# Other slots for the small products, the routing and the dispatch in an attention and expert kernel

### What is the reference?

```python
# x: 8 batches x 512 tokens x 128, f32; 16 heads of 8
z = layernorm(x)                              # zT, then qv: queries and values
xw = einsum('bhtd,hde->bhte', z_h, w_att_val)
att = softmax(einsum('bhte,bhse->bhts', xw, z_h) / sqrt(8))
o = einsum('bhts,bhsd->bhtd', att, v_h)       # avT, oT
x = x + o @ out_w.T + out_b                   # out
y = layernorm(x)                              # yT
logits = relu(y @ rw1 + rb1) @ rw2 + rb2      # hid (4 parts), logT, logit
vals, ids = top_k(logits, 2); probs = softmax(vals)
pos = cumsum(one_hot(ids)) - 1                # rank: place of a token at its expert
disp = zeros(8, 512, 128).at[ids, min(pos, 511)].add(y * (pos < 512))
eo = relu(disp @ ew1 + eb1) @ ew2 + eb2
x = x + sum over both choices of eo[ids, pos] * probs * (pos < 512)
```

### What does the change do?

- The table of small products is laid out anew: each even slot of each batch holds one, so that `avT`, `rank`, `logit`, `zT`, `qv`, `hid` and `logT` move. `SMALL_APART` keeps other places for `zT` and `qv` of the first two batches and for `rank` of the batch before the last.
- The routing steps of a batch move from three stretches into the table `ROUTE` (`ROUTE_APART` for the batch before the last), and run later within the batch; the exponential of the gap moves with them.
- Three buffers of rows (`rec`, `slot`) in place of two, each with its own semaphore `rec_out`. The dispatch of a batch runs two rows per group during the following four groups.
- The normalisation of the input (`normalise_in`) moves from the third to the first group of a batch, the destinations from the second to the fourth.
- PSUM banks and their turns stay as they are.

```diff
@@ -39,6 +39,7 @@
 NTOK = NB * T
 REC = C + 2
+RECS = 3
 SCALE = float(D) ** -0.5
 EPS = 1e-5
...
@@ -50,14 +51,23 @@
 SMALL = [
-    (0, 0, "qv", "act", 1, 1), (0, 3, "avT", "dve", 0, 0), (0, 6, "oT", "act", -1, 0),
-    (0, 7, "rank", "dve", -2, 0),
-    (1, 0, "out", "dve", -1, 0), (1, 3, "avT", "dve", 0, 0),
-    (2, 0, "yT", "act", -1, 0), (2, 2, "hid", "act", -1, 0), (2, 3, "avT", "dve", 0, 0),
-    (2, 4, "hid", "act", -1, 1), (2, 6, "hid", "act", -1, 2),
-    (3, 0, "hid", "act", -1, 3), (3, 2, "logT", "act", -1, 0), (3, 3, "avT", "dve", 0, 0),
-    (3, 4, "zT", "act", 2, 0), (3, 5, "logit", "dve", -1, 0), (3, 6, "qv", "act", 2, 0),
+    (0, 0, "qv", "act", 1, 1), (0, 2, "logit", "dve", -2, 0), (0, 4, "avT", "dve", 0, 0), (0, 6, "oT", "act", -1, 0),
+    (1, 0, "out", "dve", -1, 0), (1, 2, "zT", "act", 2, 0), (1, 4, "avT", "dve", 0, 0), (1, 6, "qv", "act", 2, 0),
+    (2, 0, "yT", "act", -1, 0), (2, 2, "hid", "act", -1, 0), (2, 4, "avT", "dve", 0, 0), (2, 6, "hid", "act", -1, 1),
+    (3, 0, "hid", "act", -1, 2), (3, 2, "hid", "act", -1, 3), (3, 4, "avT", "dve", 0, 0), (3, 4, "rank", "dve", -2, 0),
+    (3, 6, "logT", "act", -1, 0),
 ]
+
+SMALL_APART = [
+    (1, 6, "rank", "dve", -2, 0), (3, 4, "zT", "act", 2, 0), (3, 6, "qv", "act", 2, 0),
+]
+
+ROUTE = {(0, 3): (2, 3), (0, 5): (4, 5), (0, 6): (6,), (0, 7): (7,),
+         (2, 0): (8,), (2, 1): (9,), (2, 2): (10,), (2, 3): (11,), (2, 5): (12,), (2, 6): (13,),
+         (3, 0): (14,), (3, 1): (15,), (3, 5): (17, 18), (3, 6): (19, 20), (3, 7): (21,)}
+ROUTE_APART = {(0, 3): (2, 3), (0, 5): (4, 5, 6, 7), (0, 6): (8, 9, 10), (0, 7): (11, 12, 13),
+               (1, 5): (14, 15), (1, 7): (17, 18, 19, 20, 21)}
+E_GAP, E_GAP_APART = (2, 4), (1, 1)
 def live(i, n):
...
@@ -69,6 +79,11 @@
     if count > 0:
         eng.wait_ge(sem, count)
+
+
+def apart(name, i, part):
+
+    return (name, i) == ("rank", NB - 2) or name in ("zT", "qv") and part == 0 and i in (0, 1)
 def small_uses(G, j):
...
@@ -78,8 +93,11 @@
         if (at_g, at_j) == (g, j):
             i = G - 1 if name == "avT" else b + ahead
-            if live(i, NG if name == "avT" else NB):
+            if live(i, NG if name == "avT" else NB) and not apart(name, i, part):
                 uses.append((name, reader, i, part))
+    for at_g, at_j, name, reader, ahead, part in SMALL_APART:
+        if (at_g, at_j) == (g, j) and apart(name, b + ahead, part):
+            uses.append((name, reader, b + ahead, part))
     return uses
...
@@ -192,7 +210,7 @@
         mv_b = sb("mv_b", [P, TT, 2])
         ln_b = sb("ln_b", [P, 3, TT])
-        rec = [sb(f"rec{i}", [P, TT, 2, REC]) for i in range(2)]
+        rec = [sb(f"rec{i}", [P, TT, 2, REC]) for i in range(RECS)]
         yT = sb("yT", [P, T])
         hid = sb("hid", [P, HC, T])
...
@@ -358,7 +377,8 @@
                 need(sp, y_bias, 2 * (e - 1))
                 weights_2(e, r)
-            sp.wait_ge(rec_out, 16 * 2 * TT * NB)
+            for i in range(RECS):
+                sp.wait_ge(rec_out[i], 16 * 2 * TT * ((NB - 1 - i) // RECS + 1))
             rows(0, 0)
             rows(1, 1)
...
@@ -640,7 +660,8 @@
                         if reader == "act":
                             read_out(name, i, part)
-                    if (G % GB, j) == (0, 3) and live(G // GB - 2, NB):
+                    at = E_GAP_APART if G // GB == NB else E_GAP
+                    if (G % GB, j) == at and live(G // GB - 2, NB):
                         act.wait_ge(gap_done, G // GB - 1)
                         act.activation(e_gap[:, :], gap[:, :], ACT.Exp).then_inc(egap_done, 1)
...
@@ -816,9 +837,9 @@
                 elif h == 16:
                     last()
-                    need(v, rec_out, 16 * 2 * TT * (i - 1))
-                    step(v.tensor_copy(rec[i % 2][:, :, 0, C], den[:, :]))
-                    step(v.tensor_tensor(rec[i % 2][:, :, 1, C], e_gap[:, :], den[:, :], ALU.mult))
+                    need(v, rec_out[i % RECS], 16 * 2 * TT * (i // RECS))
+                    step(v.tensor_copy(rec[i % RECS][:, :, 0, C], den[:, :]))
+                    step(v.tensor_tensor(rec[i % RECS][:, :, 1, C], e_gap[:, :], den[:, :], ALU.mult))
                     v.wait_ge(dve_full, dve_turn("rank", i))
                     ranks = dve_banks("rank", i)[:, 0, :]
...
@@ -874,19 +895,13 @@
                     elif j == 2:
                         statistics(x2, stat_b, (2, 3), st2_q)
-                    elif j == 4:
+                    elif j == 3:
                         need(v, y_norm, TT * k)
                         gather(stat_b, mv_b, st2_q, k, stat_b_done)
                         if k == NB - 1:
                             normalise_last(k)
-                if live(k, NB) and g == 3 and j > 5:
-                    for h in ((2, 3), (4, 5))[j - 6]:
-                        route(k, h)
-                if live(i, NB) and g == 0 and j < 6:
-                    for h in ((6, 7), (8, 9), (10, 11), (12,), (13,), (14, 15))[j]:
-                        route(i, h)
-                if live(i, NB) and g == 1 and j > 4:
-                    for h in ((17, 18), (19, 20), (21,))[j - 5]:
+                if live(i, NB):
+                    for h in (ROUTE_APART if i == NB - 2 else ROUTE).get((g, j), ()):
                         route(i, h)
             for G in range(FIRST, LAST):
...
@@ -1125,9 +1140,9 @@
                     pool.indirect_dma_start(
                         out=rec_d, out_offset=bass.IndirectOffsetOnAxis(
-                            ap=slot[k % 2][:, c, tt, :].bitcast(U32), axis=0),
-                        in_=rec[k % 2][:, tt, c, :], in_offset=None, bounds_check=NE * CAP - 1,
-                        oob_is_err=False).then_inc(rec_out, 16)
+                            ap=slot[k % RECS][:, c, tt, :].bitcast(U32), axis=0),
+                        in_=rec[k % RECS][:, tt, c, :], in_offset=None, bounds_check=NE * CAP - 1,
+                        oob_is_err=False).then_inc(rec_out[k % RECS], 16)
             def add_bias(b):
                 need(pool, dve_read, dve_turn("out", b - 1))
...
@@ -1148,19 +1163,17 @@
                 if G == -2:
                     scales_in(slice(1, NB), 0)
-                if g == 2 and live(b + 1, NB - 1):
+                if g == (2 if b < 0 else 0) and live(b + 1, NB - 1):
                     normalise_in(b + 2)
                 if g == 3 and live(b, NB):
                         pool.wait_ge(dve_c, 3)
                     add_bias(b)
-                if live(b - 2, NB) and g == 1:
+                if live(b - 3, NB):
+                    dispatch(b - 3, range(2 * g, 2 * g + 2))
+                if live(b - 2, NB) and g == 3:
                     destinations(b - 2)
-                if live(b - 2, NB) and g > 0:
-                    dispatch(b - 2, (range(0, 1), range(1, 4), range(4, 6))[g - 1])
-                if live(b - 3, NB) and g == 0:
-                    dispatch(b - 3, range(6, 8))
-            dispatch(NB - 1, range(6, 8))
+            dispatch(NB - 1, range(2 * TT))
             def scatter(e, r):
```

More of the change, by code:

```diff
@@ L213, in build @@
         slot_f = sb("slot_f", [P, 2, TT, 1])
-        slot = [sb(f"slot{i}", [P, 2, TT, 1], I32) for i in range(2)]
+        slot = [sb(f"slot{i}", [P, 2, TT, 1], I32) for i in range(RECS)]
         token = sb("token", [P, 1, TT])
@@ L245, in build @@
         x0_in, x_rest_in = sem("x0_in"), sem("x_rest_in")
-        rec_blank, y_blank, rec_out = sem("rec_blank"), sem("y_blank"), sem("rec_out")
+        rec_blank, y_blank = sem("rec_blank"), sem("y_blank")
+        rec_out = [sem(f"rec_out{i}") for i in range(RECS)]
         pool_c, dve_c, act_c, pe_c = sem("pool_c"), sem("dve_c"), sem("act_c"), sem("pe_c")
@@ L456, in small @@
                         pe.wait_ge(y_norm, TT * i + tt + 1)
-                        mm = pe.transpose(bank[:, tt * P:(tt + 1) * P], rec[i % 2][:, tt, 0, 0:C], ident[:, :])
+                        mm = pe.transpose(bank[:, tt * P:(tt + 1) * P], rec[i % RECS][:, tt, 0, 0:C], ident[:, :])
                 elif name == "qv":
@@ L723, in normalise_last @@
             def normalise_last(k):
-                r = rec[k % 2]
-                v.wait_ge(rec_out, 16 * 2 * TT * (k - 1))
+                r = rec[k % RECS]
+                v.wait_ge(rec_out[k % RECS], 16 * 2 * TT * (k // RECS))
                 v.wait_ge(stat_b_done, k + 1)
@@ L846, in route @@
                     last()
-                    v.tensor_copy(slot[i % 2][:, :, :, :], slot_f[:, :, :, :]).then_inc(route_done, 1)
+                    v.tensor_copy(slot[i % RECS][:, :, :, :], slot_f[:, :, :, :]).then_inc(route_done, 1)
             def maximum(X, u):
@@ L1086, in normalise_sum @@
             def normalise_sum(k):
-                r = rec[k % 2]
+                r = rec[k % RECS]
                 pool.wait_ge(stat_b_done, k + 1)
-                need(pool, rec_out, 16 * 2 * TT * (k - 1))
+                need(pool, rec_out[k % RECS], 16 * 2 * TT * (k // RECS))
```

(2 more changed lines are left out.)

### What did one profiled run look like?

One profiled execution on the slowest core, in us unless ns is written; L12 is line 12 of the kernel. 1 busy time (PEld: TensorE's weight loads), 2 busy tenths in 40 slices (PEclk: granted clock), 3 DMA queues, 4 the chain that ended last, 5 costly groups with the idle time before them and its releaser, 6 DMA issues.

```text
span 578.8 us, 9511 instructions
## 1 busy us (share of the span) xinstructions
PE 497.1 (86%) x3039; PEld 176.0 (30%) x3039; DVE 417.7 (72%) x767; ACT 346.6 (60%) x676; POOL 311.3 (54%) x677
## 2 busy tenths in 40 slices
PE   4489999999999999999999999999999440999920
PEld 2022222223323222332233233222322210577720
DVE  3899888878987997899789879978961420344454
ACT  2037787787787778777876877787688120322200
POOL 5955433664188538646862885386173255155540
PEclk9999999999999999999999999999999875899975
DMA  6346544374427534432552244144210001244258
GB/s 197 57 91 147 95 109 102 84 150 100 96 52 159 120 83 66 84 72 20 100 79 56 56 59 75 36 71 81 38 22 4 0 4 39 56 127 144 81 182 290
DMA packets 127913, 50.38 MB, mean 87 GB/s; under 512 B 105961, under 2 KB 120001, under 8 KB 127864
## 3 DMA queue, kind: packets, MB, share of 16 engines
q1 hardware_dynamic: 123064, 44.82, 37.1%
q0 software_dynamic: 3072, 2.52, 1.5%
q10 hardware_dynamic: 1728, 2.43, 1.1%
HBM read 13.64 MB, written 14.78 MB: 49 GB/s over the span
## 4 chain that ended last, share of the span: by engine, by line
PE 69%; POOL 6%; DVE 6%; DMA 6%; issue 4%; ACT 4%; SPq 2%; POOLq 0%; ACTq 0%; DVEq 0%
PE ps L428 18%; PE ps L404 15%; PE ps L416 10%; PE ps L529 5%; PE ps L543 5%; PE ps L472 4%; PE ps L434 4%; ACT probs L595 3%; DVE neg_max L854 3%; PE ps L462 3%; DMA qm<-qa 2%; PE ps L467 2%; POOL dispatched_rows L1126 1%; PE ps L481 1%; PE ps L476 1%
## 5 line engine op out<-in xcount | busy, mean ns | idle before, releaser
L854 DVE TENSOR_REDUCE neg_max<-ps 128x2 f32<-128x1024 f32 x256 | 308.7, 1219 | 37.3 <-PE ps L416 35.6
L595 ACT ACTIVATE probs<-ps 128x512 f32<-128x512 f32 x512 | 272.7, 605 | 78.9 <-PE ps L404 78.7
L404 PE MATMUL ps<-qm,ks 64*128 64x512 bf16 x512 | 136.0, 386 | 7.7 <-ACT probs L595 5.5
L416 PE MATMUL ps<-ks,qs 64*128 64x512 bf16 x512 | 134.9, 390 | 6.1 <-DVE neg_max L854 5.6
L428 PE MATMUL ps<-probs,va 128*9 128x512 f32 x1024 | 133.9, 595 | 0.1
L404 PEld LDWEIGHTS ps<-qm,ks 64*128 64x128 bf16 x512 | 35.5, 93 | 150.8 <-ACT probs L595 114.8
L1126 POOL DMA_INDIRECT dispatched_rows<-rec,slot x64 | 64.2, 1003 | 25.0 <-issue 16.3
L1062 POOL TENSOR_SCALAR qa<-neg_max 128x16 bf16<-128x16 f32 x32 | 8.4, 262 | 100.2 <-DVE neg_max L854 100.1
L1169 POOL DMA_INDIRECT expert_rows<-y,meta x32 | 31.2, 976 | 40.4 <-DVE y L925 34.6
L416 PEld LDWEIGHTS ps<-ks,qs 64*128 64x128 bf16 x512 | 34.4, 96 | 33.1 <-DVE neg_max L854 18.1
L472 PE MATMUL ps<-yT,rw_s 128*128 128x512 f32 x64 | 37.0, 670 | 0.8 <-ACT yT L626 0.8
(11 more groups left out here) (140 smaller groups left out, 540.0 us busy)
## 6 DMA issues: line engine op xcount, KB each, us to landing
expert_rows<-blank SPq DMA_DIRECT2D x16, 256.0 KB, 2.9
w<-in_L_ffn_ew_dram SPq DMA_DIRECT2D x16, 256.0 KB, 3.1
probs<-expert_rows SPq DMA_DIRECT2D x16, 256.0 KB, 5.7
dispatched_rows<-blank SPq DMA_DIRECT2D x4, 520.0 KB, 3.1
rec_l<-dispatched_rows SPq DMA_DIRECT2D x8, 260.0 KB, 3.9
x_all<-in_L_attn_x_dram SPq DMA_DIRECT2D x8, 256.0 KB, 5.1
out_dram<-probs ACTq DMA_DIRECT2D x8, 256.0 KB, 4.9
dispatched_rows<-rec,slot POOLq DMA_INDIRECT x64, 2.3
```

The source lines that it names most:

```text
L404: pe.matmul(act_bank("exp", G, 2 * j + i), ks[G % 4][head, pair, st * P:(st + 1) * P], qm[G % 2][head, pair, :], start=True, stop=True).th ...
L416: mm = pe.matmul(dve_banks("plain", X, u)[:, i, :], qs[X % 2][head, pair, tt * P:(tt + 1) * P], ks[X % 4][head, pair, :], start=True, stop ...
L595: act.activation(probs[:, st, 2 * pair + i, :], act_bank("exp", G, 2 * j + i), ACT.Exp, scale=SCALE).then_inc(act_read, 1)
L854: v.tensor_reduce(neg_max[X % 2][:, pair, tt, :, 0], dve_banks("plain", X, u), AXIS.X, ALU.max, negate=True).then_inc(dve_read, 1)
```

### How fast was the old version?

| | before |
|---|---|
| time, median of 3 runs (lowest to highest) | 581.66 us (580.41 to 583.36) |
| profiled execution, its time | 580.55 us |
| its span | 578.8 us |
| TensorE busy | 497.1 us (86%) |
| VectorE busy | 417.7 us (72%) |
| ScalarE busy | 346.6 us (60%) |
| GpSimd busy | 311.3 us (54%) |
| share of TensorE in the chain that ended last | 69% |

### Faster or slower?

New time over old: 1.0098, so slower.

| | before | after |
|---|---|---|
| time, median (lowest to highest), 5 runs each | 581.61 us (580.41 to 583.36) | 587.28 us (586.89 to 587.99) |
| ratio to before, 95% interval | | 1.0098 [1.0077, 1.0119] |
| span of the profiled execution | 578.8 us | 585.5 us |

The change made the kernel slower by 5.7 us, or 1.0%. To see where, the span is cut at events that both traces have; every number is a difference of start times in the traces. The first and the last "copy of the values" are ScalarE's first and last `av` (end of group 0 and of group 31); "power" is GpSimd's `pow` in the last normalisation, "mask" VectorE's last `mask`, and the last eight rows are those of batch 7.

What follows compares the result with a forecast made beforehand. The prediction took TensorE to set the pace between 77 and 424 us. It summed -4 us in the attention and +3 us at the end to a net -1 us: 580.6 us, range 576.5 to 585.2.

Steps and rivals of the forecast that it cites:

- One product in each even slot wins 4 us in the attention.: Attention: one small product per even slot removes most of TensorE's wait for exponentials, 3 us, plus 1 us elsewhere.
- The half about the exponentials: Attention: TensorE's 3.3 us wait for exponentials to free a score bank mostly goes, counted as 3 us.
- The 3 + 1 us: Attention: 3 us from TensorE's wait for exponentials and 1 us for the rest of the stage, 4 us in all.
- VectorE is not the limit: Attention: routing steps lie on VectorE, busy 51.16 of 58 us against TensorE's 56.50; no cost counted.
- What can be won is TensorE's idle time: From 77 to 424 us: spreading wins only TensorE's idle time; its two largest waits total 4.6 us.
- The last eight rows start some 3 us later.: End: rows dispatched a batch later queue on GpSimd, delaying the last batch's rows to the experts by some 3 us.
- the sum: End, GpSimd after the last normalisation: 458.8 + 14 x 1.27 + 1.55 = 478.1, where the mask was ready at 474.2.
- The other side that was named: Whole kernel: idle time only changes places, nothing won in the slots, 3.2 us lost at the end: 584.9 us; no chance of its own.

### Why was the prediction wrong?

The forecast was 580.6 us (576.5 to 585.2), from 4 us won in the attention and 3 us lost at the end. Measured were 587.28 us against 581.61, slower by 1.0%. The main cause is that the transposes of the values (`avT`) went into the even slots along with the other products, and mostly stood alone there: with `avT` alone put back into the odd slots the kernel took 581.76 us, 1.001 of the kernel before, and the attention, from the first to the last of ScalarE's copies of the summed values, 395.9 us in place of 400.0. The second cause, which the forecast had, is the late dispatch: with the eight rows of batch 5 alone moved ahead of the last normalisation the kernel took 582.52 us. With both it took 577.60 us, 0.993 of the kernel before [0.9909, 0.9952].

- **"One product in each even slot wins 4 us in the attention."** This step failed: the attention became 1.3 us longer (400.0 against 398.7 us). The half about the exponentials holds: TensorE's wait for them fell from 3.3 to 1.0 us between 77 and 424 us. But the forecast counted even slots by products, as if all small products were alike. `avT` is read by VectorE and takes one of its two pairs of banks; then TensorE needs the other pair again at once, whose maxima run for 1.23 us, and in an even slot it has only 0.66 us of `avT` in between. It waited 0.45 us on average behind `avT`, and 0.77 us where the rank followed: 13.9 us for VectorE from 77 to 424 us, against 0.7 before. The price is less than the waits: a group of a middle batch with `avT` alone in an even slot was 0.24 us longer than with `avT` in the odd one (13.02 against 12.78 us), and the group in which the rank stood beside it was not longer at all (13.52 against 13.62 us). Over the whole attention it was 4.1 us.
- **What is left of the 4 us.** With `avT` in the odd slots the attention was 2.8 us shorter than before the change. Of these, about 0.9 us came with GpSimd's new order alone (the kernel before with the late dispatch and the moved input normalisation and destinations: 397.8 us), so the new slots and routing steps together won about 1.9 us. The 3 + 1 us counted for them were too many even without the error on `avT`.
- **"VectorE is not the limit"**, taken from 51 of 58 us busy against TensorE's 56.5. It was said of the routing steps, which no run moved alone; the maxima and the pairs of banks were never held against the new places. A mean of 88% for VectorE beside 97% for TensorE says nothing of a single slot, and behind `avT` it was VectorE that TensorE waited for.
- **"What can be won is TensorE's idle time", some 5 us.** The bound was read from a number that doesn't carry it. TensorE's idle time from 77 to 424 us rose from 5.6 to 16.2 us, but the attention grew by 1.3 us only. A busy stretch also holds gaps: the four products of an even slot took from 326.84 to 327.38, 0.54 us, in one slot of the kernel before, and from 324.57 to 325.27, 0.70 us, in another, both counted as busy throughout. The Trainium skill says in "Perfetto Trace Analysis", section "Identifying the Most-Contended Engine", that the busy share of matmuls is no good measure of how close a kernel is to its roofline, since they are pipelined. The trace agrees in so far as 10.6 us more of visible idle time went with 1.3 us more of attention.
- **"The last eight rows start some 3 us later."** Right, and for the reason given: 14 rows and the destinations of batch 6 stood in GpSimd's queue behind the last normalisation. From the last mask to the first of the last eight rows it took 6.58 us in place of 3.11; with the rows of batch 5 moved ahead, 3.12 again. From the end of the power to the destinations of the last batch the sum had 19.3 us (rows at 1.27 us, destinations at 1.55); it took 19.9 us, with rows at 1.27 and destinations at 1.44.
- **Not foreseen: 1.55 us more between the last copy of the values and the last mask.** Of these, 1.3 us are three groups of TensorE's products that ran longer at half clock, `out` above all (2.05 us in place of 1.13); the section on the hardware has the rows. Moving the rows of batch 5 ahead did not bring this back, so it isn't the pile. The new slots aren't needed for it either: the kernel before with the late dispatch alone also had `out` at 2.05 us. Why the clock fell sooner stays open.
- **The other side that was named**, nothing won and 3.2 us lost, gave 584.9 us. It left out that spreading could cost something.

### What carries over to other kernels?

Where two engines are nearly equally busy (here 97% and 88%), plan slot by slot and not by the mean: between two products that use the same PSUM buffer, the producer needs as much other work as the reader takes, here 1.23 us of maxima against 0.66 or 1.6 us of products. So count the work between two such products, not the products per slot: here `avT` cost 0.24 us a group where it stood alone between them, and nothing where another product stood beside it. A wait in the profile is no price either; the lengths of the groups gave that. When work is put off, look at the last round: what was hidden in the steady part queues up in front of the last item, and is cheap to pull forward if the engine idled there.

### What did the runs show of the hardware?

After the attention TensorE's work thins out, and its granted clock falls from full to half (0.50, the 1.2 GHz level). The windows from 455 to 460 us (columns as above), first of the kernel before:

```profile
455.00:460.00 5.00, 0.91 (x6) 0.56 (x4) 2.93 (x13) 0.00 (x0) 2.20 (x7) 0.85 0.00 0
```

and of the kernel after:

```profile
455.00:460.00 5.00, 2.32 (x19) 2.20 (x19) 2.95 (x16) 0.69 (x2) 0.07 (x1) 0.50 0.00 0
```

By single microseconds the clock was full until 458 us before, where TensorE had been idle since 455.4 us. After, it fell between 454 and 455 us, although TensorE had been busy for 0.84, 1.00, 1.00 and 0.25 us of the four microseconds from 450 to 454. The eight products of `out`, alike in both, took 1.13 us before and 2.05 us after:

```profile
454.25 1.13 PE L467 MATMUL ps<-w_out,oT 128*128 128x128 f32 x8 [0.58 <-ACT oT L626]
```

```profile
455.81 2.05 PE L487 MATMUL ps<-w_out,oT 128*128 128x128 f32 x8 [0.84 <-ACT oT L646]
```

That is 0.9 of the 1.55 us that the chain from the last copy of the values to the last mask lost; the four transposes behind it (1.36 and 1.51 us) and the eight `hid` products (5.47 and 5.66 us) make it 1.3. The other kernels show the same. Where `out` took 1.13 us (the kernel before, and two made from it), the stretch from the last copy of the values to the last power took 7.15 to 7.16 us; where it took 2.04 or 2.05 us, 8.07 to 8.37 us; and 7.74 us where it took 1.68. One of the slow ones, the kernel before with the late dispatch alone, has the old order of slots and routing. From the last power to the last mask the eight kernels differ between 16.25 and 17.47 us, and within 0.1 us that is the difference in the transposes and `hid` products, which took 6.83 to 8.05 us together. What made the clock fall when it did, no run shows.

The Trainium skill, "TensorE: Matmul & The Clock Gate", section "What's actually happening", says that the slow clock is the resting state and that activity lifts it. The trace agrees: while TensorE worked through the `hid` products, from 461.67 us before and 464.29 us after, the granted clock rose again, between 464 and 466 us before (0.67 there, 1.00 behind) and between 468 and 470 us after (0.93).

GpSimd's indirect DMAs were very regular: one behind the other each took 0.97 us (the first of a run about 1.07) and 0.30 us to the next, 1.27 us a row, before and after alike.
